# The first NMF reconstruction ahead of the MLP, its weights first, and rounding on a scaled sum

### Which function is being tuned?

```
def reference(x, ...):
    # 1: shifted-window attention (8 heads, 8x8 windows) with rms norms, then an MLP 96 -> 384 -> 96 with gelu
    h   = attention(_rms(roll(x, -4)), w_qkv, w_proj) rolled back + x
    x   = h + gelu(_rms(h, norm2_w) @ w_mlp1 + b_mlp1) @ w_mlp2 + b_mlp2
    # 2: fixed point, then a depthwise 3x3 convolution with weights rounded to powers of 2
    xq  = clip(floor(x / 2**-16) * 2**-16, -2**15, 2**15 - 1)
    x   = depthwise_conv(xq, w) + bq
    # 3: gate from mean, max and min of each channel
    x   = sigmoid(logits[:, :, None, None] + x)
    # 4: NMF convolution in 6 groups, 25 iterations, then an MLP
    wp  = abs(Wc) / sum(abs(Wc));  wt = transpose_kernel(wp, 6)
    xin = max(layernorm(x), EPS);  xin = xin / sum(xin)
    h   = full(1 / 96)
    for _ in range(25):
        recon = conv2d(h, wt, 6)
        h = h * conv2d(xin / max(recon, EPS), wp, 6)
        h = h / max(sum(h), EPS)
    x = x + h
    return x + (gelu(layernorm(x) @ w_fc1 + b_fc1) @ w_fc2 + b_fc2)
```

### What does the change do?

- TensorE makes the first reconstruction behind the mean squares of the second norm, ahead of the MLP, and the four fillers there are gone. The three other groups of fillers have a third or half as many products, three times or twice as wide.
- The PSUM banks of the second norm, the MLP, the taps and the gate are others, as banks 0 to 2 hold the reconstruction.
- VectorE takes the absolute values of the three input sides (index 1) first, and GpSimd multiplies these three first, with a semaphore of their own; TensorE waits for the output sides only before the iterations.
- Rounding: ScalarE makes xb = (x + b) / FIX while the MLP runs; VectorE adds the scaled MLP output to it, clips in the conversion to integers, and compares on the scaled values. An instruction of VectorE per image (`clip`) is gone. low(0) stands ahead of to_int(1).
- ScalarE has high(0) ahead of the load of the sigmoid table.

```
-        VAR_A, VAR_C = (6, 7), (0, 2)
-        F1, F2 = ((1, 3, 4), (6, 7, 0)), (5, 6)
-        TAPS, GATE, BIAS = (5, 4), 7, 5
+        VAR_A, VAR_C = (6, 7), (3, 6)
+        F1, F2 = ((3, 4, 5), (7, 3, 4)), (6, 5)
+        TAPS, GATE, BIAS = (6, 7), 4, 5
...
             for c in range(PAIRS):
-                pool.wait_ge(S["w_abs"], 2 * c + 2)
+                pool.wait_ge(S["w_abs"], c + 1)
                 w_in = band[:, 1, c].rearrange("p n o -> p (n o)")
                 at = PAIRS * GC + c
-                nc.gpsimd.tensor_scalar(w_in, w_in, wrec[:, at:at + 1], 0.0, ALU.mult, ALU.add).then_inc(S["w_norm"], 1)
+                nc.gpsimd.tensor_scalar(w_in, w_in, wrec[:, at:at + 1], 0.0, ALU.mult, ALU.add).then_inc(S["w_in"], 1)
+            for c in range(PAIRS):
+                pool.wait_ge(S["w_abs"], PAIRS + c + 1)
                 w_out = band[:, 0, c].rearrange("p n (s o) -> p (n s) o", o=GC)
...
+                    if (j, m) == (1, 0):
+                        act.wait_ge(S["d_bm"], 1)
+                        for h in range(IMGS):
+                            nc.scalar.activation(xb[:, h, :], x[:, h, :], ACT.Identity, scale=1.0 / FIX, bias=bm2_up[:, 0:1]
+                                                 ).then_inc(S["d_xb"], 1)
-            load_functions(act, SIGMOID_SET)
...
             high(0)
+            load_functions(act, SIGMOID_SET)
             high(1)
...
             absolute_weights(0, 1)
+            absolute_weights(1, 1)
             after(3)
...
-            absolute_weights(0, 0)
+            absolute_weights(2, 1)
             after(5)
...
-            absolute_weights(1, 1)
             after(7)
...
             over_sums(0)
             after(8)
             nc.vector.tensor_tensor(pw, l1i[:, 1, :].bitcast(F32), up, ALU.mult).then_inc(S["tap"], 1)
+            over_sums(1)
+            absolute_weights(0, 0)
             absolute_weights(1, 0)
-            over_sums(1)
...
             attention_residual(1)
+            absolute_weights(2, 0)
...
-            absolute_weights(2, 1)
-            absolute_weights(2, 0)
+            nc.vector.tensor_scalar(bm2_up[:, :], v(V_BM2), 1.0 / FIX, None, ALU.mult).then_inc(S["d_bm"], 1)
...
             def residual(j):
                 dve.wait_ge(S["d_f2"], j + 1)
-                nc.vector.scalar_tensor_tensor(out=x1[:, j, :], in0=bank[F2[j]][0:DIM, 0:PIX], scalar=v(V_BM2), in1=x[:, j, :],
-                                               op0=ALU.add, op1=ALU.add).then_inc(S["d_x1"], 1)
-
-            def clip(j):
+                dve.wait_ge(S["d_xb"], j + 1)
+                nc.vector.scalar_tensor_tensor(out=x1[:, j, :], in0=bank[F2[j]][0:DIM, 0:PIX], scalar=1.0 / FIX, in1=xb[:, j, :],
+                                               op0=ALU.mult, op1=ALU.add).then_inc(S["d_x1"], 1)
+
+            def to_int(j):
                 dve.wait_ge(S["d_x1"], j + 1)
-                nc.vector.tensor_scalar(x1[:, j, :], x1[:, j, :], -BOUND, BOUND - 1, ALU.max, ALU.min).then_inc(S["d_clip"], 1)
-
-            def to_int(j):
-                dve.wait_ge(S["d_clip"], j + 1)
-                nc.vector.tensor_scalar(qi[:, j, :], x1[:, j, :], 1.0 / FIX, None, ALU.mult).then_inc(S["d_int"], 1)
+                nc.vector.tensor_scalar(qi[:, j, :], x1[:, j, :], -BOUND / FIX, (BOUND - 1) / FIX, ALU.max, ALU.min).then_inc(S["d_int"], 1)
 
             def rounded_up(j):
                 dve.wait_ge(S["d_int"], j + 1)
-                nc.vector.scalar_tensor_tensor(out=pixels(qg, j), in0=qi[:, j, :], scalar=FIX, in1=x1[:, j, :], op0=ALU.mult, op1=ALU.is_gt
+                nc.vector.scalar_tensor_tensor(out=pixels(qg, j), in0=x1[:, j, :], scalar=-BOUND / FIX, in1=qi[:, j, :], op0=ALU.max, op1=ALU.is_lt
                                                ).then_inc(S["d_gt"], 1)
...
-            for step in (residual, clip, to_int, rounded_up):
+            for step in (residual, to_int, rounded_up):
                 step(0)
             for part in range(4):
                 round_down(0, part)
-            for step in (residual, clip, to_int):
-                step(1)
+            residual(1)
             low(0)
+            to_int(1)
             rounded_up(1)
...
-            def keep_busy(products, b, at=0):
+            def keep_busy(products, b, at=0, wide=1):
-                zeros = nc.const_aps.tensor(0.0, [128, 128], F32)
+                zeros = nc.const_aps.tensor(0.0, [128, 128 * wide], F32)
                 for _ in range(products):
-                    nc.tensor.matmul(bank[b][0:32, at:at + 128], zeros[:, 0:32], zeros, start=True, stop=True)
-            keep_busy(9, 4)
+                    nc.tensor.matmul(bank[b][0:32, at:at + 128 * wide], zeros[:, 0:32], zeros, start=True, stop=True)
+            keep_busy(3, 4, wide=3)
...
-            keep_busy(9, 4)
+            keep_busy(3, 4, wide=3)
...
-            keep_busy(2, PROB[2])
+            keep_busy(1, PROB[2], wide=2)
...
             for j in range(IMGS):
                 pe.wait_ge(S["c_sq"], j + 1)
                 nc.tensor.matmul(bank[VAR_C[j]][0:DIM, 0:PIX], mean_mat, sq[:, j, :], start=True, stop=True).then_inc(S["c_var"], 1)
-                keep_busy((0, 4)[j], SCORE[3])
+            pe.wait_ge(S["h_init"], 1)
+            pe.wait_ge(S["w_in"], PAIRS)
+            reconstruction(0, 0)
+            reconstruction(0, 1).then_inc(S["rec0"], 1)
             pe.wait_ge(S["m1_fold"], 1)
...
-            pe.wait_ge(S["w_norm"], 2 * PAIRS)
-            pe.wait_ge(S["h_init"], 1)
-            reconstruction(0, 0)
-            reconstruction(0, 1).then_inc(S["rec0"], 1)
...
+            pe.wait_ge(S["w_out"], PAIRS)
```

More of the change, by code:

```diff
@@ L209, in program @@
         x1 = sb("x1", [DIM, IMGS, PIX])
+        xb = sb("xb", [DIM, IMGS, PIX])
+        bm2_up = sb("bm2_up", [DIM, 1])
         qi = sb("qi", [DIM, IMGS, PIX], I32)
@@ L260, in program @@
             ld_band
-            a_sq a_var a_ln a_rs a_xn w_fold w_row w_inv w_sums w_rec w_abs w_norm m1_fold
+            a_sq a_var a_ln a_rs a_xn w_fold w_row w_inv w_sums w_rec w_abs w_in w_out m1_fold
             b_qk b_kn b_qn b_v b_q b_kh b_kb b_ka b_kp b_va b_s b_mx b_sub b_exp b_pt b_pta b_ptd b_sums b_ln b_rs b_o b_ao b_pb b_pbs b_pr b_h
-            c_sq c_var c_ln c_rs c_xn d_f1 d_g d_f2 d_x1 d_clip d_int d_gt d_qn d_hi d_lo diag_made
+            c_sq c_var c_ln c_rs c_xn d_f1 d_g d_f2 d_bm d_xb d_x1 d_int d_gt d_qn d_hi d_lo diag_made
             f_c f_y f_min f_sum g_mm g_cmb g_log g_lgs f_s
@@ L376, in _ @@
             for c in range(PAIRS):
-                pool.wait_ge(S["w_abs"], 2 * c + 2)
+                pool.wait_ge(S["w_abs"], c + 1)
                 w_in = band[:, 1, c].rearrange("p n o -> p (n o)")
                 at = PAIRS * GC + c
-                nc.gpsimd.tensor_scalar(w_in, w_in, wrec[:, at:at + 1], 0.0, ALU.mult, ALU.add).then_inc(S["w_norm"], 1)
+                nc.gpsimd.tensor_scalar(w_in, w_in, wrec[:, at:at + 1], 0.0, ALU.mult, ALU.add).then_inc(S["w_in"], 1)
+            for c in range(PAIRS):
+                pool.wait_ge(S["w_abs"], PAIRS + c + 1)
                 w_out = band[:, 0, c].rearrange("p n (s o) -> p (n s) o", o=GC)
                 nc.gpsimd.tensor_tensor(w_out, w_out, wrec[:, c * GC:c * GC + GC].unsqueeze(1)
-                                        .to_broadcast([128, len(NEAR) * SLOTS, GC]), ALU.mult).then_inc(S["w_norm"], 1)
+                                        .to_broadcast([128, len(NEAR) * SLOTS, GC]), ALU.mult).then_inc(S["w_out"], 1)
         @block.scalar
@@ L1044, in _, with reconstruction @@
             mm.then_inc(S["k_bias"], 1)
+            def reconstruction(j, part, taken=None):
+                for n, (dy, dx) in enumerate(NEAR):
+                    for k, g in enumerate(PART_GROUPS[part]):
+                        (c, h), (q, to) = FACTOR_PLACE[g], RATIO_PLACE[g]
+                        rows, out = half_parts(h), image[j][half_parts(to), q, 0:OCOL]
+                        mm = nc.tensor.matmul(outer(out, dy, dx), band[rows, 1, c, n], square(hf[rows, j, c]), start=(n == 0),
+                                              stop=(n == len(NEAR) - 1), skip_group_check=True)
+                        if taken and n == 0 and k == 1:
+                            mm.then_inc(S[taken], -1)
+                return mm
             for j in range(IMGS):
@@ L1073, in _ @@
             mm.then_inc(S["d_f2"], 1)
[L1076 to L1086, removed]
             def reconstruct(j, part):
```

### What does the profiler show before the change?

The page is one execution under the profiler, slowest core; times in us unless marked ns, Lnnn a source line. Parts: engine busy times, 40 slices in busy tenths (PEclk is TensorE's granted clock), DMA queues, the critical chain, the costliest instruction groups (busy, mean ns, idle before and its releaser), DMA issues.

```text
span 199.5 us, 12932 instructions; the slowest of 8 cores (197.9 to 199.5 us)
## 1 busy us (share of the span) xinstructions
PE 187.1 (94%) x5900; PEld 160.2 (80%) x5900; DVE 146.0 (73%) x614; ACT 102.4 (51%) x365; POOL 11.1 (6%) x23
## 2 busy tenths in 40 slices
PE   8999999999889999999999999999999999999994
PEld 6748579668778888988888889888888898888762
DVE  2799888675767777787777777877777778777552
ACT  2686674473345445445454454454544544555182
POOL 5350700000000000000000000000000000000000
PEclk9999999999999999999999999999999999999999
DMA  2791000000000000000000000000000000000001
GB/s 75 122 283 45 5 0 0 5 3 3 3 3 2 0 0 0 0 0 0 3 0 0 0 0 0 0 0 2 0 0 0 2 0 0 2 0 0 7 0 39
DMA packets 1489, 3.01 MB, mean 15 GB/s; under 512 B 288, under 2 KB 800, under 8 KB 1472
## 3 DMA queue, kind: packets, MB, share of 16 engines
q1 hardware_dynamic: 1360, 2.69, 5.7%
q10 hardware_dynamic: 112, 0.11, 0.2%
HBM read 2.60 MB, written 0.20 MB: 14 GB/s over the span
## 4 chain that ended last, share of the span: by engine, by line
PE 75%; ACT 14%; DVE 6%; issue 3%; DVEq 0%
PE image L1101 26%; PE image L1082 21%; PE sums L1116 9%; ACT ry L516 4%; ACT image L514 4%; PE image L921 3%; DVE hf L857 3%; ACT sums L522 3%; PE image L1131 3%; ACT sums L520 2%; PE image L1278 1%; PE image L967 1%; PE image L1053 1%; PE image L959 1%; PE sums L959 1%
## 5 line engine op out<-in xcount | busy, mean ns | idle before, releaser
L1082 PE MATMUL image<-hf,band 64*64 64x64 f32 x2352 | 61.2, 221 | 7.1 <-DVE hf L857 6.1
L1082 PEld LDWEIGHTS image<-hf,band 64*64 64x64 f32 x2352 | 52.2, 134 | 12.7 <-DVE hf L857 9.4
L1101 PE MATMUL image<-nf,band 64*64 64x64 f32 x2400 | 58.0, 221 | 0.2
L1101 PEld LDWEIGHTS image<-nf,band 64*64 64x64 f32 x2400 | 52.3, 134 | 2.2 <-issue 0.5
L514 ACT ACTIVATE image<-image 128x162 f32<-128x162 f32 (+1 forms) x96 | 24.6, 257 | 43.0 <-PE image L1082 40.3
L831 DVE SCALAR_TENSOR_TENSOR rt<-image,ry 128x162 f32<-128x162 f32 (+1 forms) x96 | 27.1, 282 | 19.2 <-ACT ry L516 17.9
L1116 PE MATMUL sums<-hf,con 128*64 128x64 f32 x600 | 32.0, 234 | 0.1
L850 DVE SCALAR_TENSOR_TENSOR hf<-image,hf 128x128 f32<-128x128 f32 (+1 forms) x100 | 25.4, 254 | 8.3 <-PE image L1101 7.2
L857 DVE SCALAR_TENSOR_TENSOR hf<-sums,hf 128x128 f32<-128x128 f32 (+1 forms) x100 | 25.3, 254 | 6.1 <-ACT sums L522 5.4
L1116 PEld LDWEIGHTS sums<-hf,con 128*64 128x64 f32 x600 | 23.6, 136 | 5.8 <-DVE hf L850 0.3
L843 DVE SCALAR_TENSOR_TENSOR nf<-rt,ru 128x162 f32<-128x162 f32 (+1 forms) x96 | 27.0, 281 | 1.7
(11 more groups left out here) (190 smaller groups left out, 159.1 us busy)
## 6 DMA issues: line engine op xcount, KB each, us to landing
band<-in_band SPq DMA_DIRECT2D x1, 768.0 KB, 9.5
con<-in_con SPq DMA_DIRECT2D x1, 504.0 KB, 6.9
w<-in_w SPq DMA_DIRECT2D x1, 336.0 KB, 10.5
w<-in_w SPq DMA_DIRECT2D x1, 288.0 KB, 9.1
xw<-in_xw SPq DMA_DIRECT2D x1, 192.0 KB, 3.3
x<-in_x SPq DMA_DIRECT2D x1, 192.0 KB, 10.5
out<-out_t SPq DMA_DIRECT2D x2, 96.0 KB, 1.8
wqkv<-in_wqkv ACTq DMA_DIRECT2D x1, 108.0 KB, 3.5
```

What stands on the lines that cost most here:

```text
L1082: mm = nc.tensor.matmul(outer(out, dy, dx), band[rows, 1, c, n], square(hf[rows, j, c]), start=(n == 0), stop=(n == len(NEAR) - 1), skip_g ...
L1101: mm = nc.tensor.matmul(square(out), band[rows, 0, q, n], outer(nf[rows, j, q], dy, dx), start=(n == 0), stop=(n == len(NEAR) - 1), skip_g ...
```

### How fast was the old version?

| | |
|---|---|
| time, median of 3 runs | 200.85 us (200.81 to 201.27) |
| the profiled execution: its time | 201.3 us |
| its span, slowest core (3) | 199.5 us (cores 197.9 to 199.5) |
| granted TensorE clock | 1.0 of full on this core |
| busy: TensorE, VectorE, ScalarE, GpSimd | 187.1, 146.0, 102.4, 11.1 us |
| fillers (L921) | 42 matmuls, 7.2 us |
| ScalarE table loads | 5, 1283 ns each |
| first iteration begins on TensorE | 44.74 us |

### Did it help?

The kernel needs nearly the same time, 0.48% less.

The changed kernel takes 200.18 us (median of 10 runs, 199.70 to 200.46) and the kernel before 201.06 us beside it (10 runs, 200.65 to 201.95). The ratio is 0.9952, interval 0.9940 to 0.9965, by which it is 0.97 us faster (0.88 us between the two medians), in the range and on the side that was forecast. The profile after is of core 1, the slowest (198.6 us, cores 196.7 to 198.6); its own time was 200.35 us.

The account below looks back on a forecast made before the run. The prediction took a chain hopping between TensorE, VectorE and ScalarE ahead of the 25 iterations as the bound. Terms of 0.1 + 0.3 + 0.2 = 0.6 us off 200.85 gave 200.25 us, range 199.6 to 200.9.

Parts of the forecast that it names:

- three terms ahead of the iterations: Ahead of the 25 iterations: 0.1 us from VectorE's second-image row, 0.3 from xn upstream, 0.2 from wider fillers.
- Wider fillers save 0.1 us each time they are on the chain: Fillers ahead of the iterations: same columns, 12 fewer instructions, perhaps 0.1 us each time, twice on the chain.
- The term of 0.2 us: The wider fillers' share of the sum ahead of the iterations: 0.2 us of the 0.6 us.
- The reconstruction costs nothing in its new place: Ahead of the MLP: 48 matmuls (1.09 us) replace four fillers (1.07 us) while TensorE waits for xn; free.
- xn is no longer held up by GpSimd, 0.3 us: Second norm: GpSimd ends near 23.2 us, so xn escapes its last band product and the MLP begins 0.3 us earlier.
- the other side: Ahead of the iterations: xn slow-down stays, absolute values and xb each hold VectorE by 0.2 us; 201.2 us, slower 0.07.
- VectorE's row of the second image sets the end, and gains only 0.1 us: Rounding before the second image's y: without the clip but with low(0) ahead, VectorE's row is only about 0.1 us earlier.
- The first image's taps begin 0.8 us earlier: After the MLP: with the table load behind xq_high and no clip (0.32 us), taps can begin about 0.8 us earlier.

### Why was the prediction right in time and wrong in its reasons?

The forecast was 200.25 us, 0.6 us faster, from three terms ahead of the iterations. The measured gain is 0.97 us by the ratio of 0.9952 (interval 0.9940 to 0.9965; medians 200.18 against 201.06), but what the moves brought ahead of the iterations is 0.15 us (median of the cores, 34.84 to 34.69 us from the first scores to the first correlation). That the forecast time came out is luck.

**The main cause** is a stop of TensorE in the second iteration. Its instructions come in packets of 16 KB, and its stops lie 128 weight loads with their matmuls apart, which is what such a packet holds. In the kernel before, the block that begins with the 168th matmul of the loop's body was not yet at hand in the loop's first pass: TensorE stood still (0.74 us on the slowest core) inside a reconstruction that the next iteration depends on, and went on some 1.4 us after a packet had ended. The second iteration (from one update of h to the next) took 6.18 to 6.73 us instead of 5.69. With 34 filler instructions fewer (three groups wider, one gone) the boundary lies at the 201st matmul, just ahead of a wait of 0.25 us that TensorE has anyway, and the second iteration takes 5.70 us on every core. The kernel before with nothing changed but wide fillers, and one filler left out, had 5.7 us there too and ran at 0.9970 of its time (0.9954 to 0.9985). The changed kernel with all its moves, at the old number of instructions, had 6.17 to 6.45 us there and ran at 0.9991 (0.9980 to 1.0003). Two other kernels agree in the iteration and less well in time. The changed kernel with narrow fillers had 6.17 to 6.72 us there and still ran at 0.9966 (0.9948 to 0.9984). The kernel before with wide fillers and none left out had 6.3 us on five cores and ran at 0.9954 (0.9937 to 0.9972). So the stop is shown to move with the number of instructions, and to be the larger part of the gain; how much it is to a tenth of a microsecond is not. The forecast had no term for this: it took the iterations as unchanged and priced fewer fillers only by their issue time.

Point by point:

- *Wider fillers save 0.1 us each time they are on the chain.* They did not: 4.02 us both times for the first group, 2.12 and 2.06 for the second. In the kernel before with wide fillers the stretch from scores to the first correlation stayed at 34.82 us. The term of 0.2 us was mis-sized, it measured 0.06 at most; what the fewer filler instructions changed was where the blocks end.
- *The reconstruction costs nothing in its new place, as GpSimd is done with the input sides by 21 us.* GpSimd was done at 21.09 us. The place was free or nearly so: on the slowest core xn was done at 24.96 us and the MLP's first product began at 25.11, 0.15 us behind it, and in the kernel before it began 0.14 us behind it (24.52 to 24.66). The reconstruction ended just then, at 25.14, so it had nothing to spare: with GpSimd held back xn was done at 24.79 and the MLP began at 25.09, 0.30 us behind it.
- *xn is no longer held up by GpSimd, 0.3 us.* The term came true as a duration, 0.42 us for each xn where the first had taken 0.76, but not for the reason given. GpSimd was to be done near 23.2 us and was done at 24.24. Counted from the first scores, its last product ended at 14.09 us instead of 14.32 (medians of the cores), and the first xn began at 14.38 instead of 13.84: xn escaped GpSimd because it was itself late, and at its old time it would still have met it. And the same collision had moved upstream. The three input-side products, now back to back, ran from 19.42 to 21.09 us beside VectorE's small operations, two of which took 0.39 and 0.42 us instead of 0.16; the first `ao` came 0.55 us later. With GpSimd held back until `ao` was done, 0.43 us of it came back. What failed in this step is that the forecast asked only what GpSimd no longer collides with; the 0.2 us of delay that it named for the other side it put down to VectorE's own order.
- *VectorE's row of the second image sets the end, and gains only 0.1 us.* This step had the path wrong. On the slowest core it went from 6.34 us (30.13 to 36.47) to 5.79 (30.79 to 36.58) from the second MLP residual to the second image's y. In both kernels y began 0.03 us behind the last tap, and TensorE worked nearly without a pause from the first image's first tap to it. VectorE's row up to the rounded pixels did become 0.37 us shorter (1.82 to 1.45 us), as the clip of 0.3 us is gone from it, but it was not what y waited for.
- *The first image's taps begin 0.8 us earlier.* They did, counted from the first MLP residual: 3.21 us behind it before, 2.46 after (medians), as neither the reconstruction nor the table load is ahead of them any more. This was the term that counted, and the forecast had left it out of its sum. Of the 0.75 us, 0.19 were lost again between the first tap and y (5.29 and 5.48 us), most of it where TensorE waited 0.13 us for the gate's inputs. Counted from the scores the taps began 0.33 us earlier, since the MLP was 0.43 us late. How much of this is the reconstruction's and how much the rounding's and the table load's no run separates.

The sum ahead of the iterations is thus 0.43 us lost by the MLP's residual and 0.57 won behind it, some 0.15 in all. About half of the 0.43 us was lost ahead of the MLP's first product (14.74 to 14.95 us behind the scores) and the rest within the MLP; the cause of that part stays open. By these figures five sixths of the measured gain came from where the forecast did not look.

### What carries over to other kernels?

Before work moved in an unrolled program is credited with a small gain, compare stretch by stretch, past the place of the edit: a few instructions more or fewer on an engine move its block boundaries, and that can be worth more than the edit. A control costs little: the old kernel at the new count of instructions, and the new one at the old count. Where a boundary can't be avoided, let it fall just ahead of a wait that the engine has anyway, and not in the matmuls that another engine waits for. And a GpSimd job moved away from one critical VectorE instruction lands beside others, so look at what it meets there.

### What was not expected of the hardware?

- Two boundaries between TensorE's instruction blocks, 128 weight loads with their matmuls apart, have a least distance in time. In the loop's first pass they were 3.72 to 4.00 us apart on seven cores of the kernel before and 3.45 on one; after, 3.72 or 3.73 on seven and 3.47 on one. With wide fillers alone it was 4.14 or 4.15 us on five cores. The packet starts 1.0 to 1.7 us behind the crossing of a boundary, takes 0.9 to 1.4 us, and TensorE goes on some 1.4 us after its end. Where the 128 matmuls between them need less time than that, TensorE stops. The later passes of the loop, of 216 matmuls each, showed no such stop in either kernel.
- Why the stop is shorter in the changed kernel can only be argued: between its boundaries lie 24 of the slow sums matmuls (12 in 0.5 to 0.65 us) and not 12, so less time is left over. Why the first iteration varies from 5.7 to 6.7 us in these kernels was not tried; most of its stops lie at the boundary before the one told of above.
- Some VectorE instructions are held until GpSimd's instruction ends, tiny ones too: with GpSimd held back until the second norm, three of VectorE's ended at 26.33, 26.96 and 27.70 us and GpSimd's products at 26.26, 26.95 and 27.63; the second, on one column, took 0.71 us instead of 0.14. Others beside such products took no longer, as ao (0.41 us), one of whose inputs lies in PSUM. The Trainium skill, "GPSIMD Engine Reference", section "1. Specifications", says that GpSimd's SBUF interfaces are shared with VectorE, with contention for instructions that read two tensors from SBUF or run in a two-port mode. The rows agree for the operations with two tensors (xn, and `l1b` on one column). `diag` and the small ones on `l1w` were held too and read one; whether they ran in such a mode no run here shows.
